# Five mixing units of VectorE are placed in the count loop

## What was changed

`mix` takes a list of relations, so that one step of a unit can be run alone. In the count loop VectorE runs one step behind its one-hots of tiles 20, 28, ..., 92: ten steps, which are units 0 to 4. The wait for the mixing coefficients moves ahead of the loop. The places that held units 0 to 7 hold units 5 to 12; ahead of the second inner layer's input stand 26 units (13 to 38) instead of 29 (8 to 36); the places behind it hold one, two and three units as before, but the run behind the second `gated` of that layer has 9 units (45 to 53) instead of 11.

```diff
+AT = 5
+HALF_AT = [20 + 8 * n for n in range(AT * REL)]
...
-            def mix(u):
+            def mix(u, rels=range(REL)):
...
-                for r in range(REL):
+                for r in rels:
...
+            dve.wait_ge(ld_mixc, 16)
             with dve.If(strays > 0):
...
+                for u in range(AT):
+                    mix(u)
             with dve.Else():
...
                     make_d(v % VR, m, slice(t, t + 1))
+                    if v + 1 == UPTO[t] and t in HALF_AT:
+                        half = HALF_AT.index(t)
+                        mix(half // REL, [half % REL])
...
-            dve.wait_ge(ld_mixc, 16)
-            mix(0)
+            mix(AT)
...
-            mix(1)
+            mix(AT + 1)
...
-            ln_vec(1, (2,))
-            mix(3)
+            ln_vec(1, (AT + 2,))
+            mix(AT + 3)
             hT_vec(1)
-            mix(4)
-            mix(5)
+            mix(AT + 4)
+            mix(AT + 5)
             gated(0, 0)
...
-            mix(6)
-            mix(7)
+            mix(AT + 6)
+            mix(AT + 7)
             gated(0, 1)
-            for u in range(8, 37):
+            for u in range(AT + 8, 39):
                 mix(u)
...
-            mix(37)
+            mix(39)
             hT_vec(2)
-            mix(38)
-            mix(39)
-            gated(1, 0)
             mix(40)
             mix(41)
+            gated(1, 0)
             mix(42)
+            mix(43)
+            mix(44)
             gated(1, 1)
-            for u in range(43, 2 * BASES - LU):
+            for u in range(45, 2 * BASES - LU):
                 mix(u)
             mix_last()
```

## What the kernel has to compute

```python
masked = jnp.zeros_like(scores).at[-1, src, dst].set(scores[-1, src, dst])
...
def rgcn_gate_layer(x, row, col, edge_type, basis, att, gate_w, root, bias):
    w = jnp.einsum('rb,bio->rio', att, basis)        # basis: 30 x 512 x 512, att: 2 x 30
    x_j = x[col]
    for r in range(2):
        gate = jax.nn.sigmoid(x_j @ gate_w[r, :, 0])
        msgs.append(gate[:, None] * x_j @ w[r])
    msg = jnp.where((edge_type == 0)[:, None], msgs[0], msgs[1])
    agg = jax.ops.segment_sum(msg, row, num_segments=x.shape[0])
    return agg + x @ root + bias
h = jax.nn.relu(rgcn_gate_layer(x, ..., basis1, att1, ...))
out = rgcn_gate_layer(h, ..., basis2, att2, ...)
```

## The kernel as it stood

| | before |
|---|---|
| time, median of 3 runs | 648.28 us (646.93 to 651.84) |
| the profiled execution: its time, its span | 648.0 us, 646.2 us |
| TensorE (PE) busy | 604.2 us, 94% of the span |
| VectorE (DVE) busy | 505.0 us, 78% |
| ScalarE (ACT), GpSimd (POOL) busy | 183.8 us, 183.2 us |
| mean granted clock of TensorE | 0.967 of full |
| moved by DMA | 122.61 MB, mean 190 GB/s |

### One profiled run, no edit

One profiled execution on the slowest core, in us unless ns is written; L12 is line 12 of the kernel. 1 busy time (PEld: TensorE's weight loads), 2 busy tenths in 40 slices (PEclk: granted clock), 3 DMA queues, 4 the chain that ended last, 5 costly groups with the idle time before them and its releaser, 6 DMA issues.

```text
span 646.2 us, 6510 instructions
## 1 busy us (share of the span) xinstructions
PE 604.2 (94%) x2122; PEld 334.7 (52%) x2122; DVE 505.0 (78%) x1155; ACT 183.8 (28%) x322; POOL 183.2 (28%) x227
## 2 busy tenths in 40 slices
PE   4899999998899998999989996999999999999997
PEld 2544456553346643333775686454455555554544
DVE  5588879999999999665655686346899999998266
ACT  2011123310002310215730480200354445444111
POOL 7920000010010000001640182040466666661000
PEclk9799999999999998999999995799999999999999
DMA  8958449479988497900410002441477778772000
GB/s 332 331 194 315 168 139 320 170 278 422 420 326 325 139 402 306 364 11 0 196 66 0 1 2 84 196 148 48 137 233 236 226 232 231 221 237 82 1 16 32
DMA packets 27622, 122.61 MB, mean 190 GB/s; under 512 B 4400, under 2 KB 9264, under 8 KB 22592
## 3 DMA queue, kind: packets, MB, share of 16 engines
q1 hardware_dynamic: 15232, 64.40, 26.8%
q0 software_dynamic: 12352, 57.74, 26.5%
HBM read 120.56 MB, written 1.57 MB: 189 GB/s over the span
## 4 chain that ended last, share of the span: by engine, by line
PE 77%; DVE 9%; issue 5%; DMA 4%; ACT 2%; POOL 2%; SPq 0%; DVEq 0%
PE ps L1267 21%; PE ps L1607 13%; PE ps L1319 11%; PE ps L1502 7%; PE ps L1639 7%; DMA mixm<-basis_p_dram 4%; PE ps L1698 4%; PE ps L1405 4%; DVE mixm L819 3%; PE ps L1296 2%; PE ps L1688 2%; DVE mixm L834 2%; PE ps L1659 2%; POOL mixm L509 1%; PE ps L1274 1%
## 5 line engine op out<-in xcount | busy, mean ns | idle before, releaser
L819 DVE SCALAR_TENSOR_TENSOR mixm<-mixm,mixc 128x1024 f32<-128x1024 f32 x104 | 125.3, 1279 | 0.0
L520 POOL DMA_INDIRECT node<-nodes_scratch,idx x99 | 94.4, 953 | 99.1 <-DVE m_lo L1174 59.4
L1319 PE MATMUL ps<-mixm 128*128 128x512 f32 x240 | 110.3, 606 | 6.8 <-DMA mixm<-basis_p_dram 6.8
L1607 PE MATMUL ps<-w1b,node 128*128 128x512 f32 x198 | 101.0, 593 | 0.0
L715 ACT ACTIVATE m_hi<-node 128x512 fp32r<-128x512 f32 x99 | 62.9, 635 | 114.6 <-DVE node L1139 113.8
L1319 PEld LDWEIGHTS ps<-mixm 128*128 128x128 f32 x240 | 45.1, 194 | 59.2 <-issue 48.0
L1639 PE MATMUL ps<-m_hi,oh_r 128*96 128x512 f32 x99 | 74.6, 754 | 0.7 <-DVE m_lo L1174 0.7
L1139 DVE TENSOR_TENSOR node<-node,ps 128x512 f32<-128x512 f32 x99 | 67.7, 684 | 3.9 <-PE ps L1607 3.8
L482 POOL DMA_DIRECT2D mixm<-basis_d_dram x30 | 16.5, 551 | 188.3 <-DVE mixm L819 188.3
L1174 DVE SCALAR_TENSOR_TENSOR m_lo<-node,m_hi 128x512 fp32r<-128x512 f32 x99 | 68.1, 689 | 0.0
L509 POOL TENSOR_TENSOR mats<-mats 128x1152 f32<-128x1152 f32 x10 | 26.2, 2629 | 105.6 <-ACT mats L653 105.4
(11 more groups left out here) (226 smaller groups left out, 840.5 us busy)
## 6 DMA issues: line engine op xcount, KB each, us to landing
mixm<-basis_p_dram SPq DMA_DIRECT2D x40, 768.0 KB, 6.0
mixm<-basis_d_dram POOLq DMA_DIRECT2D x30, 1024.0 KB, 8.2
node<-edge_attr_dram SPq DMA_DIRECT2D x33, 192.0 KB, 3.9
mixm<-ga_w_dram SPq DMA_DIRECT2D x2, 2048.0 KB, 13.5
mixm<-w_hh_dram SPq DMA_DIRECT2D x1, 3072.0 KB, 10.7
mixm<-w_ih_dram SPq DMA_DIRECT2D x1, 3072.0 KB, 10.6
node<-roots_dram SPq DMA_DIRECT2D x1, 2048.0 KB, 9.9
mixm<-ga_w1T_dram SPq DMA_DIRECT2D x1, 2048.0 KB, 13.8
```

What stands on the lines that cost most here:

```text
L520: nc.gpsimd.indirect_dma_start(out=got[:, q, :], out_offset=None, in_=nodes_dram, in_offset=bass.IndirectOffsetOnAxis(ap=idx[:, i * LB + q ...
L819: nc.vector.scalar_tensor_tensor(out=acc, in0=basis, scalar=scale, in1=acc, op0=ALU.mult, op1=ALU.add).then_inc(mix_done, 1)
L1319: ins = nc.tensor.matmul(bank[6 + n % 2], spread[:, b // PB, j].rearrange("p r n -> p (r n)"), ring_p[:, b % PS, m * F:(m + 1) * F], start ...
L1607: nc.tensor.matmul(bank[4 + q % 3], ea[:, q // LC, cols(q % LC)], w1b[:], start=True, stop=True).then_inc(pre_mm, 1)
```

## Expected

The prediction took VectorE to become the count loop's limit in place of TensorE, and to limit the very end of the relational layers. 648.3 + 4.4 - 4.8 = 647.9 us, range 643.5 to 653.0 us.

## On the chip

New time over old: 1.0233, so slower.

The kernel takes 664.81 us (median of 10 runs, 657.54 to 667.73) against 648.70 us before; the ratio is 1.0233 with an interval of 1.0195 to 1.0272: slower, though the interval leaves open whether by more than 2%. Ratios leave out the few executions that are over 1.5% above the fastest of their kernel, so they can differ a little from the quotient of the medians. The profiled execution took 662.39 us with a span of 660.6 us. VectorE's busy time and the bytes moved are as before (504.1 us, 122.62 MB); TensorE's busy time rose by 4.5 us to 608.7 us, at a mean granted clock of 0.958 instead of 0.967. The 14.4 us more of span are idle time and slower clock.

What follows compares the result with a forecast made beforehand.

Steps and rivals of the forecast that it cites:

- The loop's cost: Count loop: a mixing step per cycle makes VectorE the limit, 5.03 against TensorE's 4.55 us; ten cycles, first partly hidden, +4.4 us.
- the time that VectorE could give: Count loop: VectorE waits 0.72 us per cycle for a ring slot, so its own work is 3.83 of 4.55 us.
- strongest way to slower: Count loop: late tiles delay ring slots, each step costs its full 1.20 us, 655.5 us; slower by over 1%: chance 0.12.
- The gain at the end of the second inner layer: End of the relational layers: the run after the second gated product drops from eleven units to nine, last step 4.8 us sooner.
- all of it can go: End of the relational layers: TensorE's waits, 2.23, about 1.7 and 0.84 us, can vanish entirely, -4.8 us.
- The waits for transfers in the first inner layer: First relational layer: the earlier transfer waits stay, since VectorE still mixes without a pause beside them; no term in the sum.
- VectorE, three units shorter ahead of the second inner layer: Relational layers, where first products end at 191.5 us: VectorE is done mixing 7.2 us sooner, then waits for TensorE.

## Looking back

### Why the prediction was wrong

The prediction was 647.9 us, within 643.5 to 653.0 us, from +4.4 us in the count loop and -4.8 us at the end of the second inner layer. Measured were 664.81 us against 648.70 us, a ratio of 1.0233 (1.0195 to 1.0272).

**The main cause was not in the sum at all: the wait for the mixing coefficients, moved ahead of the count loop.** The prediction gave this move no term, which puts it at nothing. VectorE takes its instructions in the order in which they are written, so everything behind the wait, the first one-hots too, stood still until the coefficients had landed. They were issued by GpSimd behind 12.84 us of spreading work and landed at 26.64 us, while VectorE's last instruction ahead of the wait ended at 18.2 us (32.20 less 14.01 us of idle time). The one-hots went on at 32.20 us instead of 22.02 us, 10.2 us late: 8.5 us of waiting, and most of the rest a gap in front of the loop's first instructions that grew from 3.67 to 5.47 us. TensorE waited 11.93 us for them. The diff showed the line and the code showed where the load stands in GpSimd's order; the prediction priced only the arithmetic that moved, and not the landing of the coefficients. Three runs bear the cause out. With the kernel before and only this wait moved it took 664.12 us, as much as with the whole change. With the change and the wait put at the first mixing step it took 654.35 us. With the wait left ahead of the loop and the load issued ahead of the spreading work it took 655.08 us: the late data costs, and the wait's place by itself about 0.4 us (TensorE's first row mixing of the loop at 35.45 against 35.02 us).

**The loop's cost, forecast at +4.4 us: the mechanism held, the size was too large.** With a mixing step in each cycle of eight tiles VectorE did become the limit, but a cycle took 4.87 us and not 5.03, and the loop grew by 2.9 us. Two terms were off. The first is the time that VectorE could give, read as the 0.72 us of idle time that the timeline prints in front of the row at 73.78 us in the kernel before. The rows ahead of it:

```profile
72.18 0.32 DVE L894 TENSOR_SCALAR node<-early 128x384 bf16<-128x384 f16 x1
72.41 0.41 DVE L898 TENSOR_SCALAR node<-early 128x128 bf16<-128x128 f16 x2
72.74 0.32 DVE L894 TENSOR_SCALAR node<-early 128x384 bf16<-128x384 f16 x1
```

That idle time runs from the end of one instruction to the start of the next, but an instruction of 0.32 us is followed by the next after 0.23 us where nothing holds it up (72.18 and 72.41 us). From 72.74 to 73.78 us it took 1.04 us, so 1.04 - 0.23 = 0.81 us were free, not 0.72. The second is that the first two of the ten steps only multiply and took 0.67 us each, not 1.20, which fits into the free time. The other eight come to 8 * (1.20 - 0.81) = 3.1 us, near the 2.9 us measured. With these eight emptied (8 of 1,024 columns) the loop took 46.97 us, as in the kernel before, 2.8 us less than with full steps. The prediction's strongest way to slower, in which every step costs its full 1.20 us, did not happen: of 12 us came 2.9.

**The gain at the end of the second inner layer, forecast at -4.8 us: 3.3 us came.** From the end of the first inner layer's products to the end of the second's it took 69.64 us instead of 72.91 us. The prediction took 4.8 us there as waits of TensorE for VectorE, all of which can go. Two things are off in that. First, only 2.23 + 0.84 = 3.1 us were waits. The other 1.7 us, by which 12 products took 7.11 us instead of 5.42, were TensorE's clock, whose mean granted level in that part of the kernel before was 0.75 of full (the column PEclk):

```profile
core 0: us, PE busy (x) PEld busy (x) DVE busy (x) ACT busy (x) POOL busy (x), PEclk, DMA share, GB/s
250.00:255.00 5.00, 3.93 (x7) 1.67 (x8) 5.00 (x9) 0.00 (x0) 0.00 (x0) 0.75 0.82 338
```

In the kernel after the clock stayed at 1.00 from 240 to 265 us and all 48 products ran at full pace (36 in 15.61 us, 12 in 5.42 us), so these 1.7 us did come back. Second, the waits shrank from 3.1 to 1.75 us and not to nothing, and this is the step that failed, "all of it can go". VectorE came 4.8 us earlier against TensorE, as forecast, and so its last load of bases came closer behind a 2,048 KB load that SyncE issues at TensorE's pace: 3.4 us instead of 8.3 us. It landed in 11.2 us instead of 9.1 us, and VectorE waited 1.43 us. With that other load issued some 30 us earlier, in the kernel with the wait at the first mixing step, the last bases landed in 7.0 us and both engines ran through to the end without a wait.

**What held.** The waits for transfers in the first inner layer were to stay, and the row mixing with them took 37.78 us before and 38.00 us after. VectorE, three units shorter ahead of the second inner layer, was to wait for TensorE, and did; the first inner layer's products took 20.60 us in both.

**What the sum could not hold.** TensorE's clock fell right behind the loop in the profile of the kernel after (mean granted 0.62 of full over 9 us), which cost 3.1 us against the first profile of the kernel before. A second profile of the kernel before has such a fall too and loses 1.6 us to it, so a part at least is no effect of the change. Of the change's 14.4 us of span, 11.3 lie ahead of the loop's first row mixing (the 10.2 us, and 1.1 us more for the same work of TensorE at a granted clock of 0.67 against 0.72), 2.9 in the loop, 3.1 in this fall, and -3.3 at the end; +0.4 us are left.

Without the late load the rest of the change is no gain either: 654.35 us against 648.42 us, ratio 1.0062 (1.0017 to 1.0108). Its loop costs 2.9 us and the end gives 2.0 us back in that profile (72.91 to 70.86 us); of the remainder 3.2 us are the fall of the clock behind the loop and 2.7 us the transfer waits of the first inner layer (40.48 against 37.78 us). How much of these belongs to the change and how much to the execution isn't settled.

### What to carry to other kernels

When work moves forward on an engine, its waits move too: for each, look up when what it waits for lands, and put the wait directly ahead of the first use, behind all work that doesn't need it. A load that nobody waited for may have been late all along, as here: 7.1 us of transfer, issued behind 12.8 us of another engine's work. And when one engine is moved against another, list the loads that each of them triggers: two that stood 8.3 us apart may now travel together.

### What the runs showed of the hardware that was not expected

Behind the branch at the head of the count loop, or one pair of one-hots further, VectorE executes nothing for some microseconds that the profile can only call issue: 3.67 us before, behind one pair of one-hots; 5.47 us after, directly behind the wait; 4.56 us in the kernel before with only the wait moved, behind one pair; 3.5 to 4.1 us of idle time in the kernels with the wait at the first mixing step or the load early; but 1.7 us in the second profile of the kernel before, whose loop began 4.2 us earlier than in the first (first row mixing at 30.68 us). It is paid behind the wait, not during it: with the coefficients landed at 26.64 us, VectorE started at 32.20 us. The Trainium skill (Runtime: NRT & Kernel Launch, "Instruction fetch mechanics") says that a taken branch to code outside the pages that an engine holds makes it fetch them by DMA before it goes on; the trace agrees in that a gap of 1.7 us or more is there in every profile, within two instructions behind the branch, and no run here tests the fetch itself.
